# Attention products with the values and the state as weights, and denominators from scanned keys

**Profiler page.** One profiled execution on the slowest core, in us unless ns is written; L12 is line 12 of the kernel. 1 busy time (PEld: TensorE's weight loads), 2 busy tenths in 40 slices (PEclk: granted clock), 3 DMA queues, 4 the chain that ended last, 5 costly groups with the idle time before them and its releaser, 6 DMA issues. The chain is left out here.

```text
span 851.5 us, 13515 instructions; the slowest of 8 cores (846.7 to 851.5 us)
## 1 busy us (share of the span) xinstructions
PE 798.2 (94%) x5335; PEld 564.0 (66%) x5335; DVE 505.9 (59%) x955; ACT 357.7 (42%) x606; POOL 164.4 (19%) x247
## 2 busy tenths in 40 slices
PE   2899999999999999999999796799999999999897
PEld 2688878889879788888788683122222222379797
DVE  5643555554664554564544556877888887376455
ACT  1632144611263512264322221266777777742121
POOL 2451020003020000010300101047888001100001
PEclk9999999999999999999999998589999999999999
DMA  7410001005010000010000011233442110200000
GB/s 195 123 51 26 1 5 46 1 2 9 2 63 19 1 1 2 13 44 1 30 1 2 1 45 53 74 107 88 138 142 92 27 40 24 53 1 1 1 1 25
DMA packets 21213, 32.98 MB, mean 39 GB/s; under 512 B 8113, under 2 KB 14473, under 8 KB 20897
## 3 DMA queue, kind: packets, MB, share of 16 engines
q0 software_dynamic: 4768, 16.46, 7.2%
q1 hardware_dynamic: 14399, 15.31, 6.4%
q10 hardware_dynamic: 1984, 0.36, 0.3%
HBM read 27.43 MB, written 4.57 MB: 38 GB/s over the span
## 5 line engine op out<-in xcount | busy, mean ns | idle before, releaser
L1427 DVE TENSOR_REDUCE tops<-raw 128x1 f32<-128x1024 f32 x128 | 151.9, 1219 | 35.6 <-PE raw L1534 35.6
L1511 ACT ACTIVATE pt<-shifted 128x512 f32<-128x512 f32 x242 | 132.7, 598 | 45.7 <-PE shifted L1564 44.9
L1534 PE MATMUL raw<-ks,qs 96*128 96x512 bf16 x256 | 95.3, 416 | 10.8 <-PEq L115 4.2
L1564 PE MATMUL shifted<-qs,ks 96*128 96x512 bf16 x242 | 93.8, 394 | 0.9 <-ACT pt L1511 0.5
L1564 PEld LDWEIGHTS shifted<-qs,ks 96*128 96x128 bf16 x242 | 23.0, 98 | 95.7 <-ACT pt L1511 72.0
L956 PE MATMUL num_den<-vt,work 128*128 128x65 f32 x512 | 71.1, 262 | 0.0
L1575 PE MATMUL av<-pt,v_all 128*9 128x512 f32 x512 | 67.8, 602 | 0.1
L956 PEld LDWEIGHTS num_den<-vt,work 128*128 128x128 f32 x512 | 67.4, 192 | 0.0
L846 PE MATMUL upd<-wo,work 128*128 128x256 f32 x256 | 58.0, 379 | 0.8 <-ACT work L769 0.8
L953 PE MATMUL num_den<-state,qT 128*128 128x130 f32 x256 | 55.4, 298 | 1.1 <-ACT work L788 1.1
L487 DVE TENSOR_TENSOR work<-kq,causal 128x512 f32<-128x512 f32 x64 | 41.1, 684 | 21.8 <-PE kq L917 21.8
(11 more groups left out here) (239 smaller groups left out, 1383.2 us busy)
## 6 DMA issues: line engine op xcount, KB each, us to landing
w_in<-in_L_ffn_w POOLq DMA_DIRECT2D x16, 512.0 KB, 4.9
ks<-k_parts SPq DMA_DIRECT2D x12, 288.0 KB
x<-in_x POOLq DMA_DIRECT2D x4, 512.0 KB, 4.7
x<-in_L_attn_Wf POOLq DMA_DIRECT2D x4, 512.0 KB, 4.3
x_norm<-in_x POOLq DMA_DIRECT2D x3, 512.0 KB, 5.3
k_parts<-parts SPq DMA_DIRECT2D x12, 128.0 KB, 2.3
qs<-q_parts SPq DMA_DIRECT2D x15, 72.0 KB
kT<-in_L_attn_Wk SPq DMA_DIRECT2D x1, 1024.0 KB, 7.9
```

The costliest lines, as they stand in the source:

```text
L1427: v.tensor_reduce(tops[:, g % 2, tile, half:half + 1], S1[u % 2][:, :], axis=AX.X, op=ALU.max)\
L1511: s.activation(pt[:, r % (2 * PARTIALS), :], score_bank(r), ACT.Exp, scale=KPH ** -0.5).then_inc(exp_done, 1)
L1534: last = pe.matmul(S1[unit % 2][:, part * 512:(part + 1) * 512], qs[0:ROWS, h % KEY_SETS, tile * P:(tile + 1) * P], ks[0:ROWS, h % KEY_SET ...
L1564: pe.matmul(score_bank(r), ks[0:ROWS, h % KEY_SETS, c * P:(c + 1) * P], qs[0:ROWS, h % KEY_SETS, :], start=True, stop=True).then_inc(shift ...
```

**Timings so far.**

| what | value |
|---|---|
| time, median of 3 runs | 853.39 us (853.14 to 853.51) |
| time of the profiled execution | 853.51 us |
| its span on the slowest core | 851.5 us |
| TensorE matmul busy | 798.2 us, 94% of the span |
| VectorE busy | 505.9 us, 59% |
| ScalarE busy | 357.7 us, 42% |
| GpSimd busy | 164.4 us, 19% |
| granted TensorE clock, mean of this core | 0.978 |

**Reference program.**

```python
Q = _phi((x @ Wq).reshape(b, t, H, DH)).transpose(0, 2, 1, 3)
K = _phi((x @ Wk).reshape(b, t, H, DH)).transpose(0, 2, 1, 3)
V = (x @ Wv).reshape(b, t, H, DV).transpose(0, 2, 1, 3)
S = jnp.cumsum(jnp.einsum('bhti,bhtj->bhtij', K, V), axis=2)
z = jnp.cumsum(K, axis=2)
num = jnp.einsum('bhti,bhtij->bhtj', Q, S)
den = jnp.maximum(jnp.einsum('bhti,bhti->bht', Q, z), EPS_DEN)[..., None]
out = (num / den).transpose(0, 2, 1, 3).reshape(b, t, H * DV)
return out @ Wo
```

**Patch.** It lets the values (64 columns of weights) and the state be the stationary operands, so that the outputs come out of TensorE already turned: 128 head columns by 128 rows. The turns of the outputs are gone, and so is the 65th column. The denominators are made apart: VectorE scans the keys of a pair along the 512 rows, GpSimd multiplies with the queries, TensorE sums over the head's 64 rows with 32 columns of weights, VectorE inverts and splits them into three BF16 parts, and they go out to memory and back. Four BF16 products for every half of a chunk spread them over 128 rows; ScalarE evicts these, and VectorE multiplies them on. All queries of a step are now made before the feed-forward block of the step before, which has three banks in turn instead of four. In the first step GpSimd weighs the first sums before it splits `wf1` and `wf2`. Smaller parts: gain and shift of the first norm are loaded from another queue, an identity matrix made twice is made once, the query weights `qw` are loaded late, the evictions of `twice` in the experts' stage come later, and the fill-in products at the stage's end are placed otherwise.

```diff
+            def weigh_sums(g, n):
+
+                done = g * PAIRS + n + 1
+                pool.wait_ge(keys_summed, done)
+                pool.tensor_copy(key_sums[:, n:n + 1], qz[:, n % 2, ST - 1:ST]).then_inc(qz_ready, 1)
+                pool.wait_ge(qz_ready, 2 * done - 1)
+                pool.wait_ge(q_phi, done)
+                pool.tensor_tensor(qz[:, n % 2, :], qz[:, n % 2, :], qT[:, n, :], ALU.mult).then_inc(qz_ready, 1)
...
+            def sum_keys(g, n):
+
+                v.wait_ge(k_phi, g * PAIRS + n + 1)
+                if n >= 2:
+                    v.wait_ge(den_used, g * PAIRS + n - 1)
+                v.tensor_tensor_scan(qz[:, n % 2, :], kT[:, n, :], kT[:, n, :], key_sums[:, n:n + 1] if g else 0.0,
+                                     ALU.add, ALU.max).then_inc(keys_summed, 1)
+
+            def split_denominators(g):
+
+                v.wait_ge(den_used, (g + 1) * PAIRS)
+                v.tensor_scalar(den, U[:, 0:P], EPS_DEN, None, ALU.max).then_inc(den_taken, 1)
+                v.wait_ge(den_taken, g + 1)
+                own.mark(v.reciprocal(den, den))
...
             def divide(g, ch, half):
 
-                n = 2 * ch + half
-                if n or g:
-                    v.wait_ge(o_ready, g * 8 + n)
-                v.wait_ge(nd_full, g * 8 + n + 1)
-                outs = num_den[:, :].rearrange("p (b x) -> p b x", b=2)[:, :, 0:4 * (DH + 1)].rearrange(
-                    "p b (h w) -> p b h w", h=4)
-                own.mark(v.tensor_scalar(den[:, half, :, :], outs[:, :, :, DH], EPS_DEN, None, ALU.max))
-                v.wait_ge(dve, own.n)
-                own.mark(v.reciprocal(den[:, half, :, :], den[:, half, :, :]))
-                v.wait_ge(dve, own.n)
-                v.tensor_tensor(o_rows[half].rearrange("p (b h d) -> p b h d", b=2, h=4), outs[:, :, :, 0:DH],
-                                den[:, half, :, :].rearrange("p b (h w) -> p b h w", w=1).broadcast_to([P, 2, 4, DH]),
-                                ALU.mult).then_inc(o_ready, 1)
+                v.wait_ge(spread_taken, g * 8 + 2 * ch + half + 1)
+                v.wait_ge(nd_full, g * 8 + 2 * ch + half + 1)
+                outs = oT[:, 4 * half:4 * half + 4, :].rearrange("p f s -> p (f s)")
+                v.tensor_tensor(outs, OUTS, outs, ALU.mult).then_inc(o_ready, 1)
...
+            def denominators(g, n):
+
+                pe.wait_ge(qz_ready, 2 * (g * PAIRS + n + 1))
...
+                for c in range(NT):
+                    last = pe.matmul(U[c * VM:(c + 1) * VM, 0:P], heads_of[:, VM - 2 - 2 * n:2 * VM - 2 - 2 * n],
+                                     qz[:, n % 2, c * P:(c + 1) * P], start=(n == 0), stop=(n == PAIRS - 1))
+                last.then_inc(den_used, 1)
...
+                for i in range(4):
+                    last = pe.matmul(SPREAD[:, i * P:(i + 1) * P], spread[rows, i, :], den_rows[rows, ch, :], start=True, stop=True)
+                last.then_inc(spread_full, 1)
 
             def outputs(g, ch, half):
+
+                spread_denominators(g, ch, half)
...
+                    pe.matmul(OUTS[:, cols], state[:, pair, :, :].rearrange("p o w -> p (o w)"), qT[:, pair, ch * P:(ch + 1) * P],
+                              start=True, stop=False)
+                    for o in range(2):
+                        last = pe.matmul(OUTS[o * DH:(o + 1) * DH, cols], vt[:, 2 * pair + o, :], att[:, 2 * pair + o, :],
+                                         start=False, stop=True)
+                last.then_inc(nd_full, 1)
...
+                    for n in range(PAIRS):
+                        query_projection(g + 1, n)
+                        if n == PAIRS - 2:
+                            denominators(g + 1, 0)
```

More of the change, by code:

```diff
@@ L131, in linear_attention_stage @@
         wo = sb("wo", [P, PAIRS, D])
-        qw, kw, vw = (sb(n, [P, DC, LAT]) for n in ("qw", "kw", "vw"))
+        kw, vw = (sb(n, [P, DC, LAT]) for n in ("kw", "vw"))
         ln1g, ln1b, ln2g, ln2b = (sb(n, [P, DC]) for n in ("ln1g", "ln1b", "ln2g", "ln2b"))
         qb, kb = sb("qb", [LAT, 1]), sb("kb", [LAT, 1])
-        first_exp = sb("first_exp", [P, DC])
         vb = sb("vb", [P, LAT])
-        ident = sb("ident", [P, P])
+        ident = ec.ident
+        heads_of = sb("heads_of", [P, 2 * (VM - 2) + 2])
+        spread = sb("spread", [2 * VM, PAIRS // 2, P], BF16)
+        den_rows = sb("den_rows", [2 * VM, NT, P], BF16)
+        key_sums = sb("key_sums", [P, PAIRS])
         causal = sb("causal", [P, P])
@@ L157, in linear_attention_stage @@
         feat = ex
+        den = ex[:, 0, 0:P]
+        den_parts = ex[:, 0, P:P + PARTS * P // 2].bitcast(BF16).rearrange("p (j s) -> p j s", j=PARTS)
         qT = sb("qT", [P, PAIRS, ST])
@@ L189, in linear_attention_stage @@
         Z = A + KQ
[L190 to L196, removed]
+        HIDDEN_BANKS = Z[0:3]
         V2 = KQ[1]
@@ L244, in linear_attention_stage @@
         U_USES = 3 * NT
-        FFN = [bank[:, 0:D] for bank in (NUM[0], NUM[1], U, TR)]
+        SUMS_EARLY = (1, 3, 7)
+        FFN = [bank[:, 0:D] for bank in (NUM[0], NUM[1], TR, KQ[1])]
         SMALL = 16 * 6
@@ L267, in _, with load_query_weights, stack_denominators @@
                 sp.dma_start(dst[:, :, :], by_chunk(a[name])).then_inc(w_ld, 16)
-            q_cols = by_chunk(a["L0_ffn_q_w"]).rearrange("p c (h d) -> p c h d", h=H)
-            for c in range(DC):
-                sp.dma_start(qw[:, c, :].rearrange("p (h d) -> p h d", h=H), q_cols[:, c, :, 0:KPH]).then_inc(w_ld, 16)
+            def load_query_weights():
+                sp.wait_ge(den_used, STEPS * PAIRS)
+                q_cols = by_chunk(a["L0_ffn_q_w"]).rearrange("p c (h d) -> p c h d", h=H)
+                for c in range(DC):
+                    sp.dma_start(qw[:, c, :].rearrange("p (h d) -> p h d", h=H), q_cols[:, c, :, 0:KPH]).then_inc(qw_ld, 16)
+            def stack_denominators(g):
+                sp.wait_ge(den_split, g + 1)
+                for c in range(NT):
+                    sp.dma_start(scratch["den"][:, :, c * P:(c + 1) * P], den_parts[c * VM:c * VM + H, :, :]).then_inc(den_stored, 16)
+                sp.wait_ge(den_stored, 16 * NT * (g + 1))
+                if g:
+                    sp.wait_ge(nd_full, g * 2 * NT)
+                rows = scratch["den"].rearrange("h j s -> (h j) s").rearrange("r (c s) -> r c s", c=NT)
+                n = PAIRS * PARTS
+                for half in range(2):
+                    sp.dma_start(den_rows[half * VM:half * VM + n, :, :], rows[half * n:half * n + n, :, :]).then_inc(den_ld, 16)
             def store_values(g):
@@ L304, in _ @@
         def _(pool):
+            for dst, name in ((ln1g, "L0_attn_ln1_g"), (ln1b, "L0_attn_ln1_b")):
+                pool.dma_start(dst[:, :], a[name].rearrange("(c p) -> p c", p=P),
+                               allow_slow_non_contiguous=True).then_inc(gain_ld, 16)
             pool.memset(minus_half[:, :], -0.5).then_inc(made, 1)
@@ L358, in add_input, with make_selectors @@
                 pool.wait_ge(skip_ready, g + 1)
+            def make_selectors():
+                pool.memset(heads_of[:, :], 0.0).then_inc(made, 1)
+                pool.wait_ge(made, 6)
+                for o in range(2):
+                    pool.memset(heads_of[o * DH:(o + 1) * DH, VM - 2 + o:VM - 1 + o], 1.0).then_inc(made, 1)
+                    pool.wait_ge(made, 7 + o)
+                pool.memset(part_rows[:, :, :], 1.0).then_inc(made, 1)
+                pool.wait_ge(made, 9)
+                for half in range(2):
+                    pool.affine_select(out=part_rows[:, half, :], in_=part_rows[:, half, :], compare_op=ALU.is_ge, fill=0.0,
+                                       base=-VM * half, pattern=[[-PARTS, PAIRS]], channel_multiplier=1).then_inc(made, 1)
+                    pool.wait_ge(made, 10 + 2 * half)
+                    pool.affine_select(out=part_rows[:, half, :], in_=part_rows[:, half, :], compare_op=ALU.is_ge, fill=0.0,
+                                       base=VM * half + PARTS - 1, pattern=[[PARTS, PAIRS]], channel_multiplier=-1).then_inc(made, 1)
+                    pool.wait_ge(made, 11 + 2 * half)
+                pool.tensor_tensor(part_rows[:, 0, :], part_rows[:, 0, :], part_rows[:, 1, :], ALU.add).then_inc(made, 1)
+                pool.wait_ge(made, 14)
+                pool.tensor_copy(spread[:, :, :].rearrange("p i (o d) -> p (i o) d", o=2),
+                                 part_rows[:, 0, :].rearrange("p (h o) -> p h o", o=1).broadcast_to([2 * VM, PAIRS, DH])).then_inc(made, 1)
+            def weigh_sums(g, n):
[5 more added lines that the diff above has]
+                pool.tensor_tensor(qz[:, n % 2, :], qz[:, n % 2, :], qT[:, n, :], ALU.mult).then_inc(qz_ready, 1)
             def clear_stacks():
                 pool.wait_ge(rstd_ready[2], STEPS - 1)
+                pool.wait_ge(made, 15)
                 pool.wait_ge(k_full, STEPS * PAIRS)
@@ L390, in body @@
                 add_input(g)
```

(136 more changed lines are left out.)

190 lines of the change are left out of this document (98 added, 92 removed).

**Forecast.** The prediction took TensorE to bound the first stage's four steps. TensorE saves 147 - 96 = 51 us and 14 us are given back: 853 - 51 + 14 = 816 us, 8 times in 10 within 799 to 836 us.

**Outcome.** Run time went up by 6.3%.

The changed kernel takes 909.23 us (median of 10 executions) against 853.62 us for the kernel before on the same chips: the ratio is 1.0634, with a 95% interval of 1.0612 to 1.0656, slower. (Two of the ten executions, at 948 and 982 us, were disturbed; without them the median is 907.28 us, and the ratios, the medians and the differences from here on all leave disturbed executions out.) The prediction was 816 us.

The account below looks back on a forecast made before the run.

Parts of the forecast that it names:

- What bounds the kernel: In the first stage's four steps TensorE sets the time, busy for all of 20 us in 180 to 200 us.
- The price of the old output products: Removed from TensorE: two state instructions at 217 ns, four value instructions at 139 ns, 0.99 us a head pair, 127 us.
- The price of the new ones: Added on TensorE: two state instructions at 122 ns, four value instructions at 73 ns, 0.54 us a pair, 69 us.
- The turns of the outputs: 128 TensorE instructions that turned the outputs, 157 ns each, go away: 20 us less.
- The denominators' products: Added on TensorE: 256 denominator instructions at 73 ns, 19 us, and 128 BF16 spreads, 8 us.
- The start: In the first step the sums pass through GpSimd at about 1.3 us each ahead of the values: some 4 us.
- The steps' waits: Waits in 16 chunks and four seams, as chunks shrink while VectorE's work grows: 10 us allowed.
- The way to the other side: TensorE stalls in 16 chunks (3.5 us each) and 32 sums (0.5 us each): 72 us, 874 us; slower given 0.05.

**Why the prediction was wrong.**

The prediction was 816 us, and the kernel took 907.3 us against 853.6 us before. The main cause of the slowdown has two parts of like size. The output products alternate between weights 128 and 64 columns wide: with the same products in two groups by width the kernel took 873.75 us, 33.5 us less. And the denominators, now made apart on VectorE, GpSimd and TensorE, cost more than predicted: with their making left out alone it took 868.54 us, with both edits 836.05 us, below the kernel before. The last of these kernels makes no denominators at all and is still 20 us above the forecast.

**What bounds the kernel.** The prediction said that TensorE sets the time in the four steps. That holds before and after: in 340 to 400 us of the kernel after it is busy for 19.3 of every 20 us.

**The price of the old output products: the step that failed first.** The prediction added busy time over count of the two groups, 217 ns twice and 139 ns four times, to 0.99 us a head pair. Matmuls overlap in the pipeline, so a stretch in which both groups run is counted in both. The groups by form of the kernel before in 305.9 to 308.6 us show it:

```profile
L956 PE MATMUL num_den<-vt,work 128*128 128x65 f32 x16 | 2.2, 262 | 0.0
L953 PE MATMUL num_den<-state,qT 128*128 128x130 f32 x8 | 1.7, 296 | 0.0
```

That is 3.9 us of busy time in 2.7 us. From start to start a pair took 2.72/4 = 0.68 us, so all 128 pairs took 87 us and not 127 us. 40 us of the forecast gain were never there.

**The price of the new ones: the step that failed second.** The prediction gave 0.54 us a pair, from rows in which products of one width follow each other. With one pair after the other the kernel took 0.79 us; with the products in groups 2.11/4 = 0.53 us. So the sum was right for the products without the changes, partly by luck: in groups a state instruction took 136 ns against 122 ns in the forecast and a value instruction 61 ns against 73 ns, and the two misses cancel. What it left out was the changes of width: up to 8 in a half chunk against 2 in groups, about 0.17 us each. The old and new output products together were to give -58 us and gave 99 - 87 = +12 us (99 us and not 128 times 0.79, since half of the half chunks are followed by products with 64 columns of weights and have one change less). In the kernel before, where all weights are 128 columns wide, the same grouping changed nothing (ratio 1.0005), so it is the width and not the order. The Trainium skill, "TensorEngine Tiling (Array Packing)", section Key Properties, says that changing the tiling mode drains TensorE; the trace agrees with it: at a change of width the load of the next weights starts with its product and not 0.11 us ahead, and six fewer changes a half chunk gave back 1.04 us.

**The turns of the outputs.** TensorE no longer turns the divided outputs, which was to give back 20 us. From start to start these turns took about 0.52 us for each of 32 half chunks, some 17 us: right but for the size.

**The denominators' products.** The prediction gave the sums over a head's rows 19 us and the products that spread the denominators over 128 rows 8 us. From start to start eight sum instructions take 0.36 us at the full clock, 32 times 11.5 us, and four spreads 0.33 us, 32 times 10.6 us. Together 22 us against 27 us: near enough, the sums cheaper and the spreads dearer than forecast.

**The start: mis-sized, 4 us forecast, 15.8 us measured.** This is the time by which the first values come later. With the making of the denominators left out they came 18.1 us earlier, so all of it is theirs. The 4 us were taken from GpSimd's 1.3 us a sum, as if only GpSimd could be late. In the first step the scans, the queries' last operation, GpSimd's product and TensorE's sum form one chain, a sum each 2.67 us. The order in time of VectorE in the kernel after:

```profile
42.79 0.66 DVE L541 SCALAR_TENSOR_TENSOR qT<-acc,ex 128x512 f32<-128x512 f32 x1
43.37 2.18 DVE L548 TENSOR_TENSOR_SCAN xn<-kT 128x512 f32<-128x512 f32 x1
45.48 0.66 DVE L541 SCALAR_TENSOR_TENSOR qT<-acc,ex 128x512 f32<-128x512 f32 x1
46.06 2.19 DVE L548 TENSOR_TENSOR_SCAN xn<-kT 128x512 f32<-128x512 f32 x1
```

0.66 us and 2.2 us follow each other with no gap. GpSimd in the same stretch waits for each scan:

```profile
43.20 1.27 POOL L411 TENSOR_TENSOR xn<-xn,qT 128x512 f32<-128x512 f32 x1
45.62 0.18 POOL L408 COPY key_sums<-xn 128x1 f32<-128x1 f32 x1 [1.15 <-DVE xn L548]
```

TensorE in the same stretch, with idle time before and who ended it:

```profile
47.22 0.42 PE L981 MATMUL upd<-xn,heads_of 128*32 128x128 f32 x8 [0.67 <-POOL xn L411]
49.89 0.66 PE L981 MATMUL upd<-xn,heads_of 128*32 128x128 f32 x8 [2.24 <-POOL xn L411]
52.55 0.66 PE L981 MATMUL upd<-xn,heads_of 128*32 128x128 f32 x8 [2.01 <-POOL xn L411]
56.07 0.65 PE L981 MATMUL upd<-xn,heads_of 128*32 128x128 f32 x8 [2.86 <-POOL xn L411]
...
60.79 5.49 PE L996 MATMUL acc<-wv,feat_parts 128*128 128x512 f32 x12
```

It waits for 12.0 us in all. The releaser named is GpSimd, but GpSimd itself waits for VectorE between its products. On top of that the granted clock of TensorE falls. Windows: PE, PEld, DVE, ACT, POOL busy, granted clock, DMA share, GB/s:

```profile
41.00:49.40 8.40, 4.56 (x37) 2.57 (x36) 8.40 (x7) 3.73 (x7) 4.72 (x7) 1.00 0.01 2
49.40:66.50 17.10, 8.91 (x54) 5.11 (x56) 9.29 (x11) 0.78 (x2) 9.93 (x13) 0.50 0.12 33
```

From 49.4 us on it is 1.2 GHz instead of 2.4 GHz. The same eight sum instructions then take 0.66 instead of 0.42 us, and the first values 5.4 us instead of the 2.9 us of the kernel before. The length of a scan was in no term of the prediction: 1.9 us in the mean beside GpSimd's products, 1.3 us with these cut to one column. The Trainium skill, "GPSIMD Engine Reference", section Key points, says that GpSimd shares its SBUF interfaces with VectorE and contends with VectorE instructions of two SBUF inputs; the scan's 1889 against 1280 ns agrees.

Who pays depends on who comes first. In the kernel after, among the sums for the last step:

```profile
434.94 0.69 DVE L659 TENSOR_TENSOR hidden_parts<-work,hidden_parts 128x512 fp32r<-128x512 f32 x1
...
435.02 1.74 POOL L411 TENSOR_TENSOR xn<-xn,qT 128x512 f32<-128x512 f32 x1
...
435.54 2.30 DVE L548 TENSOR_TENSOR_SCAN xn<-kT,key_sums 128x512 f32<-128x512 f32 x1
```

VectorE's two-input subtraction starts first and keeps its 0.69 us, while GpSimd's product takes 1.74 instead of 1.27 us; the scan starts behind the product and takes 2.30 instead of 1.28 us.

**The steps' waits.** 10 us were allowed for waits in the chunks and between the steps. The kernel after shows 8.2 us of waits for ScalarE's evictions behind the turned keys, where the product with `wo` had stood, and 2.7 us more for sums in the later steps. Together 10.9 us: this allowance was right. With the wait for the turned keys' eviction taken only where it is needed, on top of the grouping, the time fell by just 2.5 us, since a wait for the mask stands right behind.

**Sum.** Output products +12, turns -17, sums and spreads +22, waits at the start +12, waits for ScalarE +8 and for later sums +3, the slow clock at the first values +2.5 us: +43 us of the 53.7 us. The other 11 us are read from the trace. TensorE's other products, which both kernels have, took some 14 us longer from start to start: an instruction of the turned keys 140 instead of 122 ns, one of the product with `wo` 226 instead of 215 ns, six instructions of the key, query and feed-forward products beside the sums 1.48 instead of 1.39 us. The sums cost 1.4 us more than at the full clock, and the remaining waits were some 5 us shorter. Of this only the slower key, query and feed-forward products were tested: with the making of the denominators left out they were back at 1.40 us. Why the turned keys and the product with `wo` are slower stays open.

**The way to the other side** that the prediction named, 72 us of waits in the chunks and the feed-forward blocks, is not what happened: those waits were 10.9 us, and TensorE was mostly busy, with products that had become longer.

**What to carry to other kernels.**

- Never add the busy times of groups that overlap on TensorE to get the price of a pattern. Read the starts in the order of time: what follows one repetition until the next begins is its price.
- When products with weights of two widths are needed, take all of one width and then all of the other, and open the bank's accumulation once. Here that was 33.5 us, 4% of the kernel. Without it the turned orientation saved some 4 us of TensorE's time (outputs 12 us dearer, 17 us of turns gone), with it some 37 us.
- A side computation put on other engines has to be priced as a chain, by its slowest link and its neighbour's slowing, above all at the start of a kernel, where nothing else can cover it.

**What the runs showed of the hardware.**

- A change between f32 weights of 128 and of 64 columns costs TensorE about 0.17 us: 24 instructions took 3.15 us with eight changes, 2.11 us with two. The load of the new weights starts with its product, where without a change it starts 0.11 us ahead.
- Within one width the narrow product is cheap: with 64 columns of weights and 128 columns moved, an instruction took 61 ns from start to start in groups, against 112 ns in groups for 128 columns of weights and 65 moved.
- A scan of 128x512 f32 took 1.28 us with GpSimd nearly idle and 1.89 us in the mean beside its products, where a two-input subtraction of that size takes 0.69 us. Of a two-input VectorE instruction and a two-input GpSimd product that overlapped, the one that started second became longer: the scan up to 2.3 us, or the product 1.74 instead of 1.27 us.
- From 41.0 to 49.4 us TensorE was busy for 4.6 of 8.4 us, its granted clock still at 2.4 GHz. Then the clock fell to 1.2 GHz and stayed there until 66.5 us, and the first values took 5.4 instead of 2.9 us.
